# Attention scores contracted over 32 rows, zero padding included, instead of 16

## What was changed

The two operands of each score product are sliced over the 32 partitions of a head, instead of the 16 that hold its elements. The other 16 partitions are zero in both.

```diff
                         for h in range(2):
                             a = 2 * hp + h
-                            pe.matmul(k.ps[:, 2 * (u % 2) + h, 0:(qt + 1) * P], qs[32 * a:32 * a + HD3, b, qt * P:(qt + 1) * P],
-                                      ks[32 * a:32 * a + HD3, b, 0:(qt + 1) * P], start=True, stop=True)
+                            pe.matmul(k.ps[:, 2 * (u % 2) + h, 0:(qt + 1) * P], qs[32 * a:32 * a + 32, b, qt * P:(qt + 1) * P],
+                                      ks[32 * a:32 * a + 32, b, 0:(qt + 1) * P], start=True, stop=True)
```

## What the kernel has to compute

```python
def attention_fwd(x, wq, wk, wv, wo, n_heads=32):
    B, T, C = x.shape                      # C = 512
    hd = C // n_heads                      # 16
    xq = (x @ wq.T).reshape(B, T, n_heads, hd)
    xk = (x @ wk.T).reshape(B, T, n_heads, hd)
    xv = (x @ wv.T).reshape(B, T, n_heads, hd)
    xq = rotary_pos_emb(xq)
    xk = rotary_pos_emb(xk)
    scale = hd ** (-0.5)
    scores = jnp.einsum('bqhd,bkhd->bhqk', xq, xk) * scale
    causal = jnp.tril(jnp.ones((T, T), dtype=bool))
    scores = jnp.where(causal[None, None], scores, NEG_INF)
    probs = jax.nn.softmax(scores.astype(jnp.float32), axis=-1).astype(xq.dtype)
    out = jnp.einsum('bhqk,bkhd->bqhd', probs, xv).reshape(B, T, C)
    return out @ wo.T
```

## The kernel as it stood

| | |
|---|---|
| time, median of 3 runs | 4139.97 us (4134.74 to 4141.36) |
| the profiled execution | 4142.94 us, span 4141.2 us |
| granted TensorE clock, mean of the span | 0.898 |
| TensorE busy in the span | 3439.5 us (83%) |
| VectorE busy | 2536.4 us (61%) |
| ScalarE busy | 1416.4 us (34%) |
| score products (line 2087) | 156.9 us in 512 products |
| products with the values (line 2113) | 159.7 us in 1280 products |
| transposes of the probabilities (line 2100) | 137.9 us in 640 transposes |

### One profiled run, no edit

How to read it: one execution, slowest core, us unless ns; L and a number is a source line. 1 busy time by engine, 2 the same in 40 slices (tenths; PEclk the granted TensorE clock), 3 DMA queues, 4 the chain that set the end, 5 groups by cost and what they waited for, 6 DMA issues and landing times. The chain is left out here.

```text
span 4141.2 us, 44677 instructions
## 1 busy us (share of the span) xinstructions
PE 3439.5 (83%) x13910; PEld 2014.9 (49%) x13910; DVE 2536.4 (61%) x3548; ACT 1416.4 (34%) x2742; POOL 1007.0 (24%) x668
## 2 busy tenths in 40 slices
PE   0698998989989952999978888957986988898887
PEld 0465665665656631555545545523433434455553
DVE  7699999999999995777762445431002001555552
ACT  0366666666665631333321111111101101444440
POOL 0546466465574622223300000000000000000000
PEclk9999999999999975999988999968998999766768
DMA  0111110111111102343301101000110100000001
GB/s 20 58 62 61 41 71 31 66 53 43 66 50 47 58 28 84 128 154 125 129 34 69 51 25 51 25 15 21 35 43 16 41 28 31 1 0 0 0 0 41
DMA packets 59151, 196.83 MB, mean 48 GB/s; under 512 B 7681, under 2 KB 8322, under 8 KB 47266
## 3 DMA queue, kind: packets, MB, share of 16 engines
q1 hardware_dynamic: 52562, 162.66, 10.5%
q10 hardware_dynamic: 6480, 33.03, 2.3%
HBM read 151.50 MB, written 44.17 MB: 47 GB/s over the span
## 5 line engine op out<-in xcount | busy, mean ns | idle before, releaser
L849 DVE TENSOR_TENSOR_SCAN S<-dt_arena 128x768 f32<-128x768 f32 x256 | 554.6, 2206 | 1.3 <-issue 1.3
L833 DVE TENSOR_TENSOR_SCAN dt_path<-dt_y,dt_floor 128x512 f32<-128x512 f32 x256 | 378.8, 1520 | 21.9 <-ACT dt_y L804 21.3
L840 DVE SCALAR_TENSOR_TENSOR ps<-dt_path 128x512 f32<-128x512 f32 x256 | 275.9, 1122 | 26.7 <-ACT dt_arena L814 15.7
L794 PE MATMUL ps<-dt_dh,dt_xh 128*128 128x256 f32 x512 | 188.4, 368 | 91.2 <-DVE ps L840 90.6
L814 ACT ACTIVATE dt_arena<-ps 128x256 f32<-128x256 f32 x512 | 201.7, 519 | 117.5 <-PE ps L794 115.0
L1182 PE MATMUL ps<-gla_wo,gla_yT 128*128 128x512 f32 x544 | 239.0, 592 | 0.7 <-ACT gla_yT L1307 0.7
L645 PE MATMUL ps<-XT,dt_wq 128*128 128x512 f32 x512 | 239.3, 611 | 0.0
L654 PE MATMUL ps<-dt_wg,XT 128*128 128x512 f32 x512 | 230.0, 592 | 0.0
L654 PE MATMUL ps<-dt_we,XT 128*128 128x512 f32 x512 | 230.0, 592 | 0.0
L784 PE MATMUL ps<-dt_dh,dt_xh 128*128 128x256 f32 x512 | 180.5, 352 | 21.8 <-POOL dt_dl L765 14.6
L695 POOL TENSOR_TENSOR dt_ahead<-dt_ahead,dt_cos 128x512 f32<-128x512 f32 x80 | 169.2, 2115 | 78.4 <-ACT dt_ahead L671 78.4
(11 more groups left out here) (376 smaller groups left out, 7388.6 us busy)
## 6 DMA issues: line engine op xcount, KB each, us to landing
ahead_qk<-dt_ahead SPq DMA_DIRECT2D x80, 256.0 KB, 2.0
gla_qkT<-ahead_qk SPq DMA_DIRECT2D x16, 1280.0 KB, 6.3
ahead_gate<-dt_ahead SPq DMA_DIRECT2D x64, 256.0 KB, 2.2
gla_dec<-gla_g_dram SPq DMA_DIRECT2D x16, 1024.0 KB, 8.3
gla_sg<-ahead_gate SPq DMA_DIRECT2D x16, 1024.0 KB, 10.7
pair_w<-in_a_wqkv SPq DMA_DIRECT2D x8, 1536.0 KB, 6.4
dt_wq<-in_a_wq ACTq DMA_DIRECT2D x9, 1024.0 KB, 5.6
dt_wg<-in_a_wg ACTq DMA_DIRECT2D x9, 1024.0 KB, 5.2
```

What stands on the lines that cost most here:

```text
L794: last = pe.matmul(self.b_bank[:, c], a[:, c, x], b[:, j, c], start=False, stop=(c == C - 1 and n == 3), skip_group_check=True)
L833: last = dve.tensor_tensor_scan(self.path[:, h, 1:], self.y[:, h, :], self.floor[:, 0:1].to_broadcast([P, D]), 0.0, ALU.subtract, ALU.subt ...
L840: last = dve.scalar_tensor_tensor(self.b_bank[:, :, h, :], after, -1.0, before, ALU.mult, ALU.subtract)
L849: dve.tensor_tensor_scan(self.track[:, h, :], self.first[:, p % 2, h], self.second[:, p % 2, h], 0.0, ALU.add, ALU.subtract)
```

## A guess before measuring

The prediction took TensorE's granted clock to limit the last attention's score stage (busy 454.18 of 509 us at 0.67), with VectorE's need capping the gain at 64 us. A third, about 22 us: 4140 - 22 = 4118 us, range 4085 to 4143.

## Timing with the edit

Run time went down by 0.5%.

| | before | after |
|---|---|---|
| time, median | 4139.97 us (4134.74 to 4141.36, 5 runs) | 4118.44 us (4116.30 to 4121.50, 5 runs) |
| ratio after / before | | 0.995, interval 0.9936 to 0.9965 |
| profiled execution, span | 4141.2 us | 4114.9 us |
| granted clock, mean of the span | 0.898 | 0.909 |
| first to last start of a score product | 3543.9 to 4050.0 us | 3541.4 to 4023.4 us |

The kernel became 21.5 us faster. Of the 26.3 us between the two profiled spans, 24.1 lie in the score stage and 2.5 us ahead of it, where both kernels execute the same instructions; what comes behind the last score product takes 91.2 and 91.5 us.

The account below looks back on a forecast made before the run.

Parts of the forecast that it names:

- At a given clock nothing changes: Score products of the last attention: a pair of 512-column products stays 2.08 us at half clock and 1.13 us at full.
- The clock is granted more often: Score stage of the last attention, 509 us at mean clock 0.67: with 32 rows the clock should rise earlier, saving about 22 us.
- a stretch of the trace before in which TensorE was busy for 12.5 us without a gap: 3907 to 3919.5 us, clock 0.50: 16-row products, up to half of it, seem to do little to raise the clock.
- The strongest rival: Zeros in the added rows do nothing or too little for the clock; time stays 4140 us; within 0.2% had chance 0.40.
- the dense stretches of the wide units: Last attention's score stage: where the clock should rise earlier; a full clock saves at most some 4 us a stretch.
- sixteen equal stretches: Last attention's scores: 16 dense stretches, from 8 blocks of four heads and two batches, at most some 4 us each.
- 64 us as the most: Score stage: 12.5 us stretches would need about 8.5 us for VectorE, so at most some 4 us each, 64 us in all.
- a third: Share of the 64 us in the score stage expected to come, about 22 us.
- these waits: Score stage: half-clock time that goes turns partly into waits of TensorE for VectorE; no separate size given.
- Its further reason for a third: Score stage: new waits of TensorE for VectorE can drop the clock again, so only about 22 us of 64 comes.

## Looking back

### Why the prediction was right

**At a given clock nothing changes.** The prediction said that 32 rows stream as fast as 16. Right: a pair of 512-column score products took 2.08 us at half clock and 1.13 us at full clock with 8, 16, 24 and 32 rows. The weight loads of the score products, 128 columns each, took from 181 to 333 ns with 16 rows and with 32; a load of 128 rows and 128 columns in the part ahead of the scores has a median of 190 ns, at full clock. The Trainium skill says the same in "TensorE: Matmul & The Clock Gate", section "LDWEIGHTS (loading the stationary operand)": the load's time goes by its columns and not by its rows. The trace agrees, with these 181 ns for 16 or 32 rows beside 190 ns for 128.

**The clock is granted more often.** This is the main cause of the outcome. In the stage of the last attention the mean granted clock rose from 0.67 to 0.77 (1.00 is 2.4 GHz, 0.50 is 1.2 GHz), with the same number of instructions, and the stage shrank from 506.1 to 482.0 us, 24.1 of the 26.3 us between the profiled spans. The busy time of untouched work went down with that of the score products: the products with the values from 155.1 to 138.8 us. The prediction had started from a stretch of the trace before in which TensorE was busy for 12.5 us without a gap and still ran at 0.50; 5.2 us of it were 16-row score products (the prediction said up to half). With 32 rows the clock was at 0.50 for 6.7 us there instead of 13.5 us. A turn of the loop has two dense stretches, one for each batch, and it was the second that changed like this; in the first the four wide pairs took 1.65, 1.65, 2.08 and 1.13 us, as in the later turns before. A turn as a whole went from 64.5 to 61.4 us, and there are eight. The Trainium skill says in "TensorE: Matmul & The Clock Gate", section "What's actually happening", that the clock gate goes by how busy TensorE has recently been. If busy means that instructions execute, these 12.5 us don't agree, and the measurement decides: how many rows the instructions have is part of it here.

**Added zeros count as rows.** The strongest rival was that rows of zeros do nothing for the clock. They do: the change gained 21.5 us with them. With 0.5 instead of zero in the added rows of the queries the kernel took 4117.5 us at 0.77, the same. Number of rows: with 24 it took 4131.2 us, with 32 it took 4118.4 us; with 8 the stage took 506.9 us against 506.1 with 16. So an effect on the clock is shown above 16 rows and not below. A chance shift of the instructions is an unlikely explanation: the three kernels with 32 rows in the wide products took 4113.8 to 4121.5 us in all their thirteen executions (medians 4117.5, 4117.9 and 4118.4 us), though their stages began at times up to 5 us apart, while the kernel before, measured a second time, took 4135.2 to 4152.5 us in ten.

**Where the gain lies.** The prediction took it from the dense stretches of the wide units. Right as to the wide units: with 32 rows only in the products of 384 and 512 columns the kernel took 4117.9 us. It counted sixteen equal stretches, though; what the trace shows is a turn shorter by 3.1 us for its two stretches, with the second much more changed than the first. VectorE's wait ahead of its widest reduce fell from 28.4 to 10.3 us, and its waits for scores as a whole by 23.1 us.

**The size.** The prediction set 64 us as the most (16 stretches at 4 us, with a guess for VectorE's waits in the 4 us) and took a third, 22 us; the stage gave 24.1 us and the medians 21.5, or 1.5 us a stretch. No row gives the third, so that the forecast came within a microsecond of the measured median is luck; the rise of the clock and the waits that take part of it back are not. TensorE's busy time in the stage fell by 46.7 us, and 21.0 us of that came back as waits for VectorE's scalings (54.8 to 75.8 us). The prediction named these waits. Its further reason for a third, that such waits drop the clock again, no run tests by itself. In the stretch that was compared the clock fell in both kernels behind the same wait of 1.16 us, 0.6 us behind its end before and 2.0 us after, so that the second 384-column pair still took 1.65 us; a further wait of 0.73 us came only when the clock had fallen. Of the 32 widest pairs 8 still took the 2.08 us of half clock, after 22 before; of the 32 pairs of 384 columns 25 stayed at half clock, after all 32.

**What stays open.** Making the 128-row mask product twice in the wide units, with 16-row scores, raised the clock from 0.67 to 0.70 and left the time at 4143.3 us: more 128-row work helps the clock, but 11.3 us went into the added products and the rest, 7.4 us, into longer waits for VectorE. The stretch of 12.5 us also holds about 4.1 us of transposes over 128 rows, the same in both kernels; what they do for the clock no run tests. With 24 rows two of ten executions had the clock of 32 rows and took 4122 us, and most took 4130 to 4135 us; only one of the fast ones was traced, and why they part was not looked into. The kernel before spreads as well: eight of 17 executions took 4135.0 to 4136.9 us and nine 4138.5 to 4150.2 us, and its two traces are of executions of 4142.9 and 4147.0 us. With 8 rows the median was 8.5 us above that of the kernel before beside it, which the traced stage doesn't show. Whether it is the rows of the loaded or of the streamed operand that count can't be told, since a product has the same in both.

### What to carry to other kernels

Where TensorE is busy without gaps and its granted clock is still 0.50, look at how many rows the products of the stretch contract over. If the partitions beside the operands already hold zeros, contracting over the whole group of 32 costs no time at a given clock and can bring the full clock sooner. Here only the wide products needed it, and the next engine in line took back part of the gain: 46.7 us less of TensorE's busy time gave 24.1 us, half a per cent of the kernel. A mean clock over the stage doesn't say where the gain lies: look at each stretch of the loop, since here the two of a turn changed unlike each other.

### What the runs showed of the hardware that was not expected

- From 8 to 16 rows nothing moved in the traced stages (506.9 and 506.1 us, clock 0.67 in both), while 24 rows reached 0.76 in the execution that was traced and 32 rows 0.77: no even slope.
- With 32 rows the clock fell into a pattern that repeated with each turn of the loop: in seven turns in a row the first batch's wide pairs took 1.65, 1.65, 2.08 and 1.13 us, and the second batch's 0.91, 1.65, 1.13 and 1.13 us (1.20 once).
- Added work made TensorE less busy: 128 more mask products, and 449.2 us busy instead of 456.6 us in 512 us, at a clock of 0.70 instead of 0.67.
- The unchanged kernel's stage varied by 3.9 us between two traces (506.1 and 510.0 us), and its time from 4135 to 4152 us over ten executions.
